# Order of copies and splits around the start of attention in a perceiver block

### Which function is being tuned?

```python
def _L0_xattn_ref(q, kv, mem, w_q, w_kv, w_concat):     # q = layernorm(x), kv = mem = ctx
    c = jnp.concatenate([mem, kv], axis=1)
    qh = (q @ w_q).reshape(B, L, N_HEAD, D_HEAD).transpose(0, 2, 1, 3)
    kvp = c @ w_kv
    k, v = (kvp[..., :D_HEAD], kvp[..., D_HEAD:])
    attn_score = jnp.einsum('bhid,bjd->bhij', qh, k) / np.sqrt(D_HEAD)
    attn_prob = jax.nn.softmax(attn_score, axis=-1)
    out = jnp.einsum('bhij,bjd->bhid', attn_prob, v)
    out = out.transpose(0, 2, 1, 3).reshape(B, L, D)
    return out @ w_concat
...
x = x + _L0_xattn_ref(_layernorm(x, axis=-1), ctx_1024, ctx_1024, ...)
x = x + _L0_attn_ref(_layernorm(x, axis=-1), ...)       # linear attention
x = x + _L0_ffn_ref(_layernorm(x, axis=-1), ...)        # top 2 of 8 experts
```

### Which lines change?

ScalarE copies the second pair of turned banks before it makes the high parts of the first queries, and VectorE copies its turned banks between the two scalings of the first keys. The token statistics come one pair earlier. The last pair of first-batch keys is split ahead of the last extremes, and the table of the box takes 8 copies in place of 16. For the second batch, one of the two kept copies of the values goes from ScalarE to VectorE. VectorE takes the scaling and splitting of the second batch's queries, in two instructions behind the values, and GpSimd splits only the second batch's keys, in four pieces. TensorE gets 18 transpositions without use ahead of the second bounds, and some transpositions change places in the last pairs.

```diff
--- before.py
+++ after.py
@@ -145,7 +145,7 @@
         queries = [region(96, [DC, N_BANK]), region(48, [DC, N_BANK])]
         qpos = [chunks(context_parts[104.25], DC), chunks(context_parts[160.25], DC)]
         qneg = [chunks(context_parts[136.25], DC), chunks(context_parts[168.25], DC)]
-        key_high, key_low = region(48, [PB * N_BANK], F16), region(56, [PB * N_BANK], F16)
+        key_high, key_low = region(56, [PB * N_BANK], F16), region(112.25, [PB * N_BANK], F16)
 
         qparts = region(32, [UNITS, L], F16)
         prob = region(64, [NP, 2 * N_BANK])
...
@@ -446,24 +446,18 @@
 
 
             pool.wait_ge(s["unit_rows"], 8)
-            pool.wait_ge(s["powers_ready"], B)
-            pool.wait_ge(s["q_pos"], B * DC)
-            pool.wait_ge(s["q_neg"], B * DC)
             pool.wait_ge(s["kv_mm"], PAIRS)
-            q = queries[1].rearrange("p c n -> p (c n)")
-            high, low = (part.rearrange("p c n -> p (c n)") for part in (qhi[1], qlo[1]))
-            nc.gpsimd.tensor_scalar(q, q, qpow[:, 1:2], None, ALU.mult).then_inc(s["late_q_scaled"], 1)
-            pool.wait_ge(s["late_q_scaled"], 1)
-            nc.gpsimd.tensor_copy(high, q).then_inc(s["late_q_hi"], 1)
-            pool.wait_ge(s["late_q_hi"], 1)
-            nc.gpsimd.tensor_tensor(low, q, high, ALU.subtract).then_inc(s["late_q_ready"], 1)
-            pool.wait_ge(s["late_q_ready"], 1)
-            pool.wait_ge(s["kv_scaled"], 3)
-            pool.wait_ge(s["last_scaled"], 1)
-            keys = kv[1].rearrange("p i n -> p (i n)")
-            nc.gpsimd.tensor_copy(key_high, keys).then_inc(s["late_key_hi"], 1)
-            pool.wait_ge(s["late_key_hi"], 1)
-            nc.gpsimd.tensor_tensor(key_low, keys, key_high, ALU.subtract).then_inc(s["late_key_lo"], 1)
+            for part in range(4):
+                if part == 0:
+                    pool.wait_ge(s["kv_scaled"], 3)
+                if part == 2:
+                    pool.wait_ge(s["last_scaled"], 1)
+                keys = kv[1][:, part * (PB // 4):(part + 1) * (PB // 4)].rearrange("p i n -> p (i n)")
+                cols = slice(part * (M // 8), (part + 1) * (M // 8))
+                nc.gpsimd.tensor_copy(key_high[:, cols], keys).then_inc(s["late_key_hi"], 1)
+                pool.wait_ge(s["late_key_hi"], part + 1)
+                nc.gpsimd.tensor_tensor(key_low[:, cols], keys, key_high[:, cols], ALU.subtract).then_inc(s["late_key_lo"], 1)
+                pool.wait_ge(s["late_key_lo"], part + 1)
 
 
         @block.scalar
@@ -532,10 +526,12 @@
 
                 act.wait_ge(s["v_tp"], b * PB + i + 1)
                 bank = value_bank(b, i)
+                if b == 0 and i == 0:
+                    act.wait_ge(s["q_ready"], DC)
                 if b and i == 0:
 
                     act.wait_ge(s["qparts_loaded0"], 16 * 12)
-                for blk in range(2):
+                for blk in range(2 - b):
                     nc.scalar.copy(kept(b, blk, i)[:, :, 0:DH], values_of(bank)[:, blk])
                 v_of = v_sb[:, b * KT:(b + 1) * KT].rearrange("p (k i t) c -> p k i t c", k=2, t=4)[:, :, i, :, 0:DH]
                 nc.scalar.copy(v_of, values_of(bank)).then_inc(s["v_hi"], 1)
@@ -554,7 +550,7 @@
                 copy_turned(pair + 1, 0)
                 copy_kv(pair)
                 copy_turned(pair + 1, 1)
-                if pair == 5:
+                if pair == 4:
                     layernorm_std(0)
                 if pair >= 5:
                     weights_high(2 * (pair - 5))
@@ -569,9 +565,10 @@
             for m in range(DC):
                 copy_queries(0, m)
                 queries_above(0, m)
-                queries_high(m)
             copy_turned(PB, 0)
             copy_turned(PB, 1)
+            for m in range(DC):
+                queries_high(m)
             for m in range(DC):
                 copy_queries(1, m)
             for pair in range(PB, PAIRS - 1):
@@ -580,14 +577,17 @@
                 if i == BOUND_AT:
                     bound_high(0)
                 copy_kv(pair)
+                if i == PB - 2:
+                    copy_turned(pair + 1, 1)
                 values_high(0, i)
-                copy_turned(pair + 1, 1)
+                if i < PB - 2:
+                    copy_turned(pair + 1, 1)
                 keys_high(i)
                 if i >= PB - 1 - DC:
                     queries_above(1, i - (PB - 1 - DC))
+            keys_high(PB - 1)
             copy_kv(PAIRS - 1)
             values_high(0, PB - 1)
-            keys_high(PB - 1)
             act.wait_ge(s["powers_ready"], B)
             last_pairs = kv[1][:, PB // 2:].rearrange("p i n -> p (i n)")
             nc.scalar.activation(last_pairs, last_pairs, ACT.Copy, scale=kinv[:, 1:2]).then_inc(s["last_scaled"], 1)
@@ -614,7 +614,7 @@
                 act.wait_ge(s["prob_slot_free"], last_step_of[b, h] + 1 + NP)
                 if (b, h) == (0, SPLIT):
 
-                    act.wait_ge(s["late_key_lo"], 1)
+                    act.wait_ge(s["late_key_lo"], 4)
                 nc.scalar.copy(whole_out[0:3 * DH + 1], psum[0:3 * DH + 1, 6 + h % 2, :]).then_inc(s["whole_read"], 1)
 
             def copy_whole(b, h):
@@ -627,6 +627,9 @@
                 exponentials(g)
                 for (b, h), last in last_step_of.items():
                     if h < SPLIT and g == last + NP:
+                        if (b, h) == (0, 0):
+
+                            act.wait_ge(s["keys_loaded1"], 16 * 6)
                         if (b, h) == (1, 0):
 
                             act.wait_ge(s["qparts_loaded1"], 16 * 12)
@@ -838,12 +841,12 @@
                 dve.wait_ge(s["box_mm"], b)
 
                 diagonal = boxw[:].rearrange("p s m o -> p s (m o)")
+                sides = kbox[rows, b].rearrange("p (s k) -> p s k", k=2)
                 for j in range(4):
-                    for k in range(4):
-                        first = DH * (k % 2) + j
-                        cols = slice(first, first + (DC - 1) * (BOX + 4) + 1, BOX + 4)
-                        last = nc.vector.tensor_copy(diagonal[DH * j:DH * (j + 1), k // 2, cols],
-                                                     kbox[rows, b, k:k + 1].broadcast_to([DH, DC]))
+                    for k in range(2):
+                        cols = slice(DH * k + j, DH * k + j + (DC - 1) * (BOX + 4) + 1, BOX + 4)
+                        last = nc.vector.tensor_copy(diagonal[DH * j:DH * (j + 1), :, cols],
+                                                     sides[:, :, k:k + 1].broadcast_to([DH, 2, DC]))
                 last.then_inc(s["ext_ready"], 1)
 
             def powers_of_keys(b):
@@ -888,6 +891,8 @@
                 bank = value_bank(b, i)
                 v_of = v_sb[:, b * KT:(b + 1) * KT].rearrange("p (k i t) c -> p k i t c", k=2, t=4)[:, :, i]
                 from_bank = psum[:, bank, :].rearrange("p (t k two d) -> p k t two d", t=4, k=2, two=2)[:, :, :, 1]
+                if b:
+                    nc.vector.tensor_copy(kept(b, 1, i)[:, :, 0:DH], from_bank[:, 1])
                 for blk in range(2):
                     last = nc.vector.tensor_tensor(v_of[:, blk, :, LOW:OC], from_bank[:, blk], v_of[:, blk, :, 0:DH], ALU.subtract)
                 last.then_inc(s["v_copied"], 1)
@@ -933,13 +937,13 @@
             box_of_keys(0)
             powers_of_keys(0)
             scale_kv(0, 0)
+            copy_turned(PB, 0)
+            copy_turned(PB, 1)
             scale_kv(0, 1)
             for m in range(DC):
                 queries_below(0, m)
                 queries_low(m)
             powers_of_values(0)
-            copy_turned(PB, 0)
-            copy_turned(PB, 1)
             nc.vector.memset(v_sb[:, 0:KT, ONE:ONE + 1], 1.0)
             nc.vector.memset(v_kept[:, 0:FIRST_KEPT, ONE:ONE + 1], 1.0)
             nc.vector.memset(v_rest[:, :, ONE:ONE + 1], 1.0)
@@ -955,27 +959,31 @@
                 keys_low(i)
                 if i >= PB - 1 - DC:
                     queries_below(1, i - (PB - 1 - DC))
+            keys_low(PB - 1)
             extremes(PAIRS - 1)
             box_of_keys(1)
             powers_of_keys(1)
             scale_kv(1, 0)
-            values_low(0, PB - 1)
             bound_gap(1)
             dve.wait_ge(s["box_read"], B)
             link(nc.vector.tensor_reduce(gap_ok[DH:DH + H, 0:1], gap[DH:DH + H, :], AX, ALU.max))
             nc.vector.tensor_scalar(gap_ok[DH:DH + H, 1:2], gap_ok[DH:DH + H, 0:1], GAP_LIMIT / SCALE, None, ALU.is_le)\
                 .then_inc(s["gap_ready"], 1)
-            bound_low(1)
+            values_low(0, PB - 1)
             dve.wait_ge(s["gap_count"], 1)
             nc.vector.tensor_scalar(go_general[0:1, 0:1], psum[0:1, COUNT_BANK, 0:1], H - 0.5, None, ALU.is_lt)\
                 .then_inc(s["flag_ready"], 1)
+            bound_low(1)
             dve.wait_ge(s["qparts_loaded0"], 16 * 12)
             nc.vector.memset(v_sb[:, KT:B * KT, ONE:ONE + 1], 1.0)
```

(20 more changed lines are left out.)

### Where does the old version spend its time?

The page is one execution under the profiler, slowest core; times in us unless marked ns, Lnnn a source line. Parts: engine busy times, 40 slices in busy tenths (PEclk is TensorE's granted clock), DMA queues, the critical chain, the costliest instruction groups (busy, mean ns, idle before and its releaser), DMA issues.

```text
span 1556.5 us, 43438 instructions
## 1 busy us (share of the span) xinstructions
PE 1494.0 (96%) x19272; PEld 989.5 (64%) x19272; DVE 1347.2 (87%) x1158; ACT 1137.4 (73%) x1345; POOL 35.9 (2%) x42
## 2 busy tenths in 40 slices
PE   8999599999999999999999999999999889988998
PEld 6666256666666666666666666666666578766786
DVE  3857799999999999999999999999999977675666
ACT  3436489999999999999999999999999641052111
POOL 1100500000000000000000000000000000000000
PEclk9999899999999999999999999999999899999999
DMA  9738040000000000000000000000000130410001
GB/s 357 268 112 251 19 118 2 2 2 2 2 2 2 2 2 2 2 2 2 2 2 2 2 2 2 2 2 2 2 2 2 56 122 0 118 46 1 0 1 54
DMA packets 38904, 61.42 MB, mean 39 GB/s; under 512 B 3331, under 2 KB 14659, under 8 KB 38467
## 3 DMA queue, kind: packets, MB, share of 16 engines
q1 hardware_dynamic: 38724, 58.71, 11.6%
HBM read 51.27 MB, written 2.10 MB: 34 GB/s over the span
## 4 chain that ended last, share of the span: by engine, by line
PE 90%; DVE 6%; issue 2%; ACT 2%; DMA 1%; SPq 0%; PEldq 0%; DVEq 0%; PEld 0%; ACTq 0%
PE psum L1429 29%; PE psum L1473 28%; PE psum L1227 13%; PE psum L1445 8%; PE psum L1268 3%; PE psum L1255 3%; PE psum L1611 1%; DVE late_parts L766 1%; PE psum L1612 1%; PE psum L1613 1%; ACT arena L603 1%; DVE arena L755 1%; DMA resid<-in_x_dram 0%; DMA arena<-in_ctx_dram 0%; DVE context_parts L766 0%
## 5 line engine op out<-in xcount | busy, mean ns | idle before, releaser
L1011 DVE TENSOR_TENSOR arena<-arena 128x2048 bf16<-128x2048 f32 (+1 forms) x512 | 1006.3, 2025 | 36.2 <-ACT arena L603 33.3
L603 ACT ACTIVATE arena<-psum 128x1024 f32<-128x1024 f32 x1024 | 965.2, 1028 | 75.0 <-PE psum L1429 74.4
L1473 PEld LDWEIGHTS psum<-arena 128*128 128x128 bf16 x14336 | 549.1, 98 | 226.9 <-DVE arena L1011 41.3
L1429 PE MATMUL psum<-arena 98*128 98x512 f16 x2048 | 614.3, 381 | 15.0 <-PEq L1411 12.6
L1473 PE MATMUL psum<-arena 128*128 128x65 f16 x14336 | 584.9, 193 | 1.4 <-DVE arena L1011 1.4
L1429 PEld LDWEIGHTS psum<-arena 98*128 98x128 f16 x2048 | 130.9, 98 | 128.9 <-ACT arena L603 112.9
L1227 PE MATMUL psum<-late_parts 128*128 128x512 f32 x864 | 204.7, 394 | 3.9 <-DVE late_parts L766 3.2
L1227 PEld LDWEIGHTS psum<-late_parts 128*128 128x128 f32 x864 | 162.3, 189 | 38.8 <-DVE late_parts L766 2.5
L1445 PE MATMUL psum<-arena,resid 128*33 128x512 f32 x496 | 131.4, 608 | 0.0
L783 DVE COPY arena<-psum 128x1024 f32<-128x1024 f32 x32 | 39.0, 1222 | 60.8 <-PE psum L1255 60.7
L717 ACT ACTIVATE arena<-psum 128x512 f32<-128x512 f32 x16 | 9.5, 598 | 96.9 <-PE psum L1227 96.9
(11 more groups left out here) (179 smaller groups left out, 674.9 us busy)
## 6 DMA issues: line engine op xcount, KB each, us to landing
arena<-in_ctx_dram SPq DMA_DIRECT2D x32, 1024.0 KB, 7.7
arena<-in_L_attn_w_qkv_dram SPq DMA_DIRECT2D x3, 1024.0 KB, 7.4
resid<-in_x_dram SPq DMA_DIRECT2D x4, 512.0 KB, 9.5
arena<-arena SPq DMA_DIRECT2D x8, 256.0 KB, 4.1
resid<-in_x_dram SPq DMA_DIRECT2D x2, 1024.0 KB, 6.6
arena<-in_L_ffn_Wu_dram SPq DMA_DIRECT2D x8, 256.0 KB, 5.2
arena<-in_L_ffn_Wv_dram SPq DMA_DIRECT2D x8, 256.0 KB, 5.3
arena<-in_L_ffn_Wo_dram SPq DMA_DIRECT2D x2, 1024.0 KB, 7.9
```

Source lines behind the costliest of these rows:

```text
L603: nc.scalar.activation(prob[:, g % NP], psum[:, sl:sl + 2, :].rearrange("p a n -> p (a n)"), ACT.Exp, scale=SCALE).then_inc(s["exp_done"], 1)
L1011: nc.vector.tensor_tensor(prob_lo[:, first:first + size].rearrange("p a n -> p (a n)"), both, hi, ALU.subtract)\
L1429: last = nc.tensor.matmul(psum[:, 2 * (g % 2) + a, :], kparts[0:3 * DH + 2, first:first + P], qparts[0:3 * DH + 2, b * H + h, :], start=Tr ...
L1473: mm = nc.tensor.matmul(psum[:, 4 + n % 2, t * OC:(t + 1) * OC], lhs, v, start=step == 0 and a == 0 and t == 0 and part == 0, stop=False, ...
```

### How fast was the old version?

| what | value |
|---|---|
| median of three runs | 1558.75 us (1557.09 to 1559.3) |
| the profiled execution | 1558.29 us, its span 1556.5 us |
| TensorE matmul busy | 1494.0 us, 96% |
| VectorE busy | 1347.2 us, 87% |
| ScalarE busy | 1137.4 us, 73% |
| GpSimd busy | 35.9 us, 2% |
| mean granted TensorE clock | 0.982 |

### What happened to the run time?

The kernel now needs 0.95% less time.

The changed kernel takes 1542.88 us (median of 4 runs, 1540.93 to 1545.77) against 1558.26 us: ratio 0.9905, 95% interval 0.9887 to 0.9922, so 15.4 us less. The profiled execution took 1544.37 us, its span 1542.3 us against 1556.5.

The account below looks back on a forecast made before the run. The prediction took TensorE in the attention loop, left alone by the change, to bound nearly all the time. From 1558.75 us it took 5, 0.5 and 8.5 us, giving 1544.75, so 1545.0 us, range 1540.0 to 1550.5.

Parts of the forecast that it names:

- two stretches: Ahead of the attention loop: between the batches, about 5 us gained, and before the attention, 8.5 us gained.
- forecast 5 us: Between the batches: both bank waits go and the second 48 projections fall from 13.23 to 11.15 us, together about 5 us.
- half a microsecond from the token statistics: Token statistics taken earlier: may add half a microsecond to the gain.
- 87.5 us was forecast: Between the batches: start of the second batch's projections, moved from 90.54 us to about 87.5.
- forecast 8.5 us at the start of the scores: Before the attention: scores start near 182.5 us instead of 190.96, 8.5 us gained.
- The named cause: Before the attention: TensorE waits for the last keys' split, 8.44 us beside GpSimd where the two instructions before took 1.40.
- The value work was to end near 182 us: Before the attention: VectorE's 16 small subtractions of about 0.27 us and eight copies end last, near 182 us.
- in time for the first products: Before the loop: VectorE's late queries end near 188 us, in time for the first products with the values.
- held as forecast: Late queries on VectorE: their second instruction may be held while GpSimd works, as the first loop subtraction was (3.50 us).
- The way to a slower kernel that the forecast named: First loop round: VectorE's queries and copies, held by GpSimd, cancel both gains; loop 3 us worse, 1562 us; slower 0.03.

### Why was the prediction right?

Forecast were 1545.0 us with a range of 1540.0 to 1550.5, measured 1542.88. The sum rested on two stretches ahead of a loop that the change leaves alone. Both gains came, for the causes named, and each was larger than forecast; a loss behind them, which the sum did not have, took a part back.

**The main cause.** Two stretches ahead of the attention loop gave the 15.4 us. Of them 5.3 us (6.2 at the loop's end) came from the order of copies between the batches: that part alone took 1552.85 us against 1558.19. The rest came from taking VectorE's and GpSimd's work on SBUF out of each other's way before and in the first rounds of the loop, by two moves. The split of the last keys ahead of the last statistics, alone, started the scores 11.2 us earlier and left the time at 1557.84 us, since GpSimd, busy with queries and keys until 197.45 us, then held the loop's first low parts. With VectorE taking the late queries as well the time fell to 1548.82, 9.4 us below the kernel before. 5.3 and 9.4 make 14.7 of the 15.4 us (6.2 and 10.1 against 15.6 at the loop's end), so beside both moves the smaller parts (four pieces on GpSimd, the box table, value copies, 18 transpositions) have little to add.

Undone one at a time in the changed kernel, the queries' move cost 5.3 us (1548.20) and the split's 4.0 (1546.85); the noise does not tell these two apart. Both kernels are still faster than the one with the part between the batches alone (1552.85): by 6.0 us without the split's move, by 4.7 without the queries' move. So the queries' move, with the smaller parts, is worth something without the split. The split was worth nothing where GpSimd kept the queries and split its keys in two long instructions; with the queries on GpSimd but its keys in four pieces, the split and the smaller parts together were worth those 4.7 us, and which of them was not tried. Nor was the queries' move alone.

**Between the batches: forecast 5 us and half a microsecond from the token statistics, measured 6.9 at the end of the context stage.** With this part alone it was 6.5; most of the rest is there already when the keys and values of the last pair are made (158.09 us against 158.48), behind transpositions that changed places. Both waits for banks went (1.37 and 1.02 us), and the second 48 projections fell from 13.23 to 11.15 us, exactly the time of the first 48, as the granted clock of 80 to 100 us went from 0.83 to 1.00. The size was off in where the projections start: 87.5 us was forecast, 86.22 measured. The low clock had not begun with the projections. Timeline of the kernel before, the last eight transpositions ahead of them:

```profile
88.65 1.97 PE L1255 MATMUL psum<-ident,arena 128*128 128x128 f32 x8 [1.02 <-ACT arena L483]
```

The eight just before, behind the first wait, took 1.06 us. From 88.6 to 90.5 us the granted clock was 0.50, so some 0.9 us of transposing was lost there as well, which the forecast did not count; now 32 transpositions run in one row of 3.65 us. The earlier statistics gave the 0.5 us that the first projections are earlier. TensorE stays nearly full to the bounds, so the gain lasted.

**Before the attention: forecast 8.5 us at the start of the scores, measured 10.2** (17.1 less the 6.9 already gained; the old time scale below is that of the kernel before, 6.9 us behind the new one). The named cause was right: the last keys' split took 8.44 us beside GpSimd and takes 1.39 ahead of it. Its price was undersized. The value work was to end near 182 us on the old time scale; it ended at 173.80 + 6.9 = 180.7. By the program the first scores do not wait for its last subtractions, only for the transpositions, of which the last ones wait for the subtraction of four pairs before. They end at 172.13, and 1.71 us later, in which TensorE's sequencer takes the branch on the flag, the scores start. With the split put back into the changed kernel the scores came 5.0 us later, at 178.84, and the kernel took 1546.85 us.

**The late queries on VectorE, "in time for the first products": right.** They ended at 179.88 us (on the old scale 186.8, forecast 188), held as forecast; but the first of the two instructions was held as well, which was not foreseen. The way to a slower kernel that the forecast named, VectorE's first loop round delayed by queries and copies, did not come: in the whole loop TensorE waited 1.6 us for low parts, against 1.4 before. Put back on GpSimd in the changed kernel, the queries cost 5.3 us: the forecast treated this move as a cost to be hidden, and it is one of the two that make the gain. That was the weak step. The forecast priced the earlier start of the scores as though it were the earlier start of the loop, and did not say that with GpSimd's old load the start is worth nothing: with the split alone moved, TensorE stood idle for 7.07 us in the loop's first steps. The sum came out because the change made both moves together.

**What was lost on the way.** The forecast calls the loop nearly all of the time. It runs from 190.96 to about 1233 us of 1556.5, two thirds, and neither it nor what follows was quite the same. The first products of the loop came 17.3 us earlier (183.09 against 200.34), its last ones 15.6. The loss lies in the first steps: at the sixth products the lead is already 15.6 us (189.61 against 205.16). In the changed kernel the granted clock is 0.50 from 180 to 185 us, when the products have already begun, and the first 16 take 1.04 us instead of 0.65 later on. Stretches of the kernel before:

```profile
195.00:200.00 5.00, 4.80 (x12) 0.77 (x12) 5.00 (x3) 3.04 (x4) 1.41 (x1) 0.50 0.51 105
200.00:205.00 5.00, 5.00 (x92) 3.59 (x90) 4.17 (x3) 4.36 (x5) 0.00 (x0) 0.92 0.93 210
```

There the loop's products began at 200.34 us, where the low clock ends, and the first 16 took 0.85 us. The earlier start ran more of the products at the lower of TensorE's two levels, 1.2 instead of 2.4 GHz. In the kernel before the fall came in 12.61 us of idle time; in the changed one it came in 175 to 180 us (0.64), behind 5 us in which TensorE was busy for 3.15. That the clock accounts for all of the 1.7 us was not tried by itself. Another 1.4 us between the loop's end and the span's end are gone in the profiled executions. The medians differ by 15.4, and no run was aimed at this part; in six of the seven traces it took 323.7 to 325.1 us, in the seventh 321.0.

So 14.0 us were forecast, the scores came 17.1 us earlier, and 15.4 us were measured. That the gain lies 1.4 us from the forecast, and not 3.1, is owed to losses that the forecast did not have; this closeness is partly luck.

### What carries over to other kernels?

An engine that waits last is not always the one whose work is to be made shorter: ask which other engine runs beside the instruction that is too long, and compare the same instruction where that engine is idle (1.39 us for two subtractions against 8.44). When two waits stand behind one another, removing the first alone can show nothing; here the split moved alone gave nothing measurable and the pair of moves 9.4 us, so a part that measures as useless should be tried once more together with its neighbour. Work put on an idle GpSimd is only free while VectorE does nothing that it can hold. Where it stays there, short instructions bound the wait of each VectorE instruction: beside a GpSimd subtraction of 8.3 us TensorE's longest wait for VectorE in the loop's first steps was 7.07 us, beside pieces that take up to 2.1 us by themselves it was 2.11.

### What did the runs show of the hardware?

In these kernels GpSimd and VectorE shut each other out for whole instructions, both ways. In the changed kernel the scaling of the queries (L984) starts at 174.47 us while GpSimd subtracts until 175.76; it ends at 176.83, 1.07 us after that, where the same instruction takes 1.30 us with the split put back. GpSimd's cast beside it takes 1.91 us instead of 1.04. VectorE's next instruction (L986) starts at 176.87, is held until the cast ends at 177.73 and takes 3.01 us, against 2.35 us in the kernel where GpSimd had ended. GpSimd's last subtraction, 2.13 us alone, then takes 4.05. VectorE's value subtractions, which have one operand in PSUM, ran at 0.27 us each beside GpSimd and were not held. The Trainium skill, page "SBUF — State Buffer", section "Who interferes with whom", states an exclusive lock of the port pair that VectorE and GpSimd share, held for the whole instruction by the one that issues first, for VectorE instructions with two SBUF inputs against GpSimd instructions that read SBUF, and for copies, casts and tensor_scalar in their two-port modes. The traces agree: each held instruction above ends one duration of its own, as measured unheld, behind the end of the other engine's instruction, to about 0.2 us.

What 18 transpositions without use ahead of the second bounds do to the clock came out in two ways. In the changed kernel they run from 158.51 us for 2.13 us, TensorE is idle for 2.35 us behind them, and the eight bound products take 3.48 us, against 3.53 in the kernel before, which has no such transpositions: nothing was gained. With the queries back on GpSimd it was the same (2.35 us of idle time, 3.58 us). With the split put back the same 18 run from 159.02 us, the idle time behind them is 1.89 us, and the eight products take 2.01 us at a granted clock of 1.00, as the first batch's eight do in a busy stretch (2.04). The traces are one execution each, so that the shorter idle time is the reason is not shown.
